# One fused two-layer kernel: attention matrices computed inside the scan, softmax inside the routed loop, a reordered stage between the layers, and products of ones on TensorE

## The chip, the cores and the metric

The kernel runs on one core of one Trainium2 chip. The time is device time of the whole program in microseconds (us). Before the change it is 533.42 us, the median of three runs (532.17 to 534.76).

## The reference, cut to what matters

Input x is (4, 256, 256) and a context is (4, 256, 128), all float32. Two layers follow each other; each adds a gated mixer and a gated mixture of experts to x:

```python
# layer 0, mixer: x += tanh(g) * mamba(ctx, layernorm(x))   scan over 256 positions, 256 channels, 16 states
# layer 0, experts: x += tanh(g) * (shared(n) / 2 + sum over 6 of 32 experts), n = layernorm(x)
# layer 1, mixer:
q = ctx @ Wq.T + bq ;  k = ctx @ Wk.T + bk          # (4, 256, 128)
att = softmax(q @ k.T, over keys)                    # (4, 256, 256)
x += tanh(g) * (applied to layernorm(x))             # row i of x's block times att, 256 by 256
# layer 1, experts: x += tanh(g) * (gated experts, 2 of 16, and a shared one), n = layernorm(x)
```

The q, k and the softmax of layer 1 read only the context and weights, so they don't depend on anything that layer 0 computes. The attention is applied along the 256 features of the normed x: for each of 8 tiles of 128 rows, the tile is transposed (2 transpositions of 128x128) and multiplied with attT of its batch.

## The kernel before, in words

The 1024 rows are 8 tiles of 128 rows (index j, NT = 8). The five engines each run one instruction stream in order and wait for each other by semaphores. In order of time the stages are:

1. Preparation of the scan (0 to about 55 us).
2. The scan in two halves p = 0 and p = 1 (about 57 to 173 us), 16 steps each, one per state. Per step PE broadcasts one row of B and one of C into PSUM (`broadcast_b`, L1125; `broadcast_c`, L1131), ScalarE (ACT) copies B to SBUF (L916) and makes two decays (L920), GpSimd (POOL) makes two inflows (L753), VectorE (DVE) runs two scans (L1589) and two products (L1597), and PE adds the products up (`ysum`, L1137). `broadcast_b` is two steps ahead. The first half is a hardware loop of two steps on each engine (`two_steps`, L1166, on PE), the second is written out, and there ACT and PE also do early parts of the first expert layer between steps. PSUM banks 0 and 7 are not in use in the first half.
3. Normalisation and routing of layer 0 (about 173 to 214 us).
4. The routed loop of layer 0: 79 tiles of 128 gathered rows. Per tile PE transposes the rows (`rows_in`, L1403), multiplies (`up`, L1412), transposes the hidden rows (`hidden_in`, L1426) and multiplies (`down`, L1438); ACT copies the transposed rows (L1050) and makes the hidden activation (L1059); DVE copies (L1902, L1904) and scales the result (`y_out`, L1887); SP stores y to DRAM; POOL gathers ahead into a ring of 38 slots (L820). POOL then brings the results back to their rows: of 6 choices k of each tile j, k < DIRECT = 4 are gathered with an add straight into xs (L837) and k = 4, 5 into free ring slots (L845), which DVE adds (`add_choice`, L1741).
5. Between the layers: once the last y is made (L1305 waits for it), PE transposes Wq, Wk and the router (L1307, L1309), computes q and k (L1315), and the 8 tiles of scores (L1324) pass through DVE's maximum (L1787), ACT's exponential (L1007), DVE's reciprocal and scaling (L1792, L1794), PE's transposition (L1332) and ACT's copy (L1012). Then a pipelined stage of 10 steps (`combine_step`, L1752) takes each tile j through: add of choice 5, statistics, deviation (L963), normed tile (L1624), two transpositions (`turn`, L1236), copy (L969), attention product (`attend`, L1257), add to xs (L1738), statistics and norm again, transpositions, copy and router product (`router_logits`, L1247). For 3 <= j < 7 PE also does half a product of the shared expert (`shared_gate_up`, L1266).
6. Routing of layer 1 (about 438 to 461 us), its routed loop of 31 tiles (to about 514 us), and the last adds and stores (to 531.6 us).

Of the kernel before, what the change touches and what calls it, by code (L numbers as in the profile page):

```python
# [11 lines left out]
ACT = mybir.ActivationFunctionType  # L12
# [133 lines left out]
class AttentionSemaphores:  # L146


    def __init__(self, new):
# [4 lines left out]
        self.e_psum = new("e_psum")  # L154
        self.neg_made = new("neg_made")
# [17 lines left out]
class NormSemaphores:  # L173


    def __init__(self, new):
        self.early_xn_out = new("early_xn_out")
        self.early_var = new("early_var")
# [8 lines left out]
class Layer:  # L187


    def __init__(self, i, done, slot_done, fetch_done, direct, spare, E, K, tiles, s, rows, y_rows, logits, cut, above, chosen, key,  # L190
# [6 lines left out]
        self.spare = spare  # L197
# [18 lines left out]
def flamingo_two_layer_kernel(nc, io, out):  # L216
# [26 lines left out]
    MAIN, MID, LATE = 26, 5, 7  # L243
    RING = MAIN + MID + LATE
    HELD = 19
    DIRECT = 4
    SPARE0 = 46
    assert TILES1 <= MAIN + MID

    with ExitStack() as stack:  # L250
# [39 lines left out]
        eps = sb("eps", [P, 1])  # L290
        wq = sb("wq", [P, P])
# [24 lines left out]
        ln_v = sb("ln_v", [P, 4, CH], on=r1a)  # L316
        r1a.close()
# [68 lines left out]
        sb("xn_gap", [P, 3584], on=r3g)  # L386
# [5 lines left out]
        hold5 = sb("hold5", [P, 7680], on=r3)  # L392
# [23 lines left out]
        att_max = sb("att_max", [P, 2 * B], on=r3)  # L416
# [3 lines left out]
        r3h = ExitStack()  # L420
        xg_late = sb("xg_late", [P, LATE, DM + E0], on=r3h)
        r3h.close()
        xnT = sb("xnT", [P, 2, T], on=r3)
# [6 lines left out]
        r3h = ExitStack()  # L430
        att = sb("att", [P, 2, L], on=r3h)
        r3h.close()
# [3 lines left out]
        qT = sb("qT", [P, T], on=r3e)  # L436
        kT = sb("kT", [P, T], on=r3e)
        r3e.close()
        r3e = ExitStack()
        tile_hot = sb("tile_hot", [P, NT, K0, TILES0], F16, on=r3e)  # L440
        r3e.close()
        hold4 = sb("hold4", [P, 2 * T], on=r3c)
# [5 lines left out]
        yt = sb("yt", [P, R, DM], on=r3)  # L448
        r3.close()
# [18 lines left out]
        for i, (E, K, tiles, H) in enumerate(((E0, K0, TILES0, H0), (E1, K1, TILES1, H1))):  # L468
# [3 lines left out]
                direct=(DIRECT, 0)[i], spare=(SPARE0, 2)[i], E=E, K=K, tiles=tiles, s=LayerSemaphores(semaphore, i),  # L472
# [16 lines left out]
        def ring_slot(ly, t):  # L489

            return ring[t % RING][:, 0:DM + ly.E]

# [13 lines left out]
        def choice_slot(ly, j, k):  # L506

            return ring[(ly.spare + choice_fetch(ly, j, k) - ly.tiles) % RING][:, 0:DM]

        def choices_added(ly, j, k):  # L510

            return (0, (K0 - DIRECT) * NT)[ly.i] + choice_fetch(ly, j, k) - ly.tiles + 1
# [4 lines left out]


        norm_order = [("moe0", j) for j in range(NT)]
        COMBINE_STEPS = NT + 2  # L520

        def combine_norms(j):

# [1416 lines left out]
```

## Time and profile before

| What | Value |
|---|---|
| Median of the runs | 533.42 us |
| The profiled execution's own time | 533.65 us |
| Its span, first to last instruction | 531.6 us |
| Mean granted TensorE clock, share of 2.4 GHz | 0.885 |
| Busy: PE, DVE, ACT, POOL | 431.5, 347.8, 236.5, 295.0 us |

The page cuts the span into 40 slices of 13.3 us. A digit is the busy share in tenths; the line PEclk gives the granted clock in tenths, so 9 is at or near 2.4 GHz and 5 is 1.2 GHz. In a timeline a row is: start, duration, engine, line, operation, output and input, count, and in square brackets how long the engine had been idle and what released it.

### The profile page before, as it was taken

How to read it: one execution, taken by the hardware profiler on the slowest of the kernel's cores; microseconds unless marked ns; L12 is line 12 of the kernel's file. 1: busy time of each engine (PE TensorE's matmuls, PEld its weight loads, DVE VectorE, ACT ScalarE, POOL GpSimd, SP SyncE). 2: the span in 40 equal slices, each digit the busy share in tenths (PEclk: the TensorE clock that was granted, in tenths of full speed). 3: DMA queues.
4: the chain of work that ended last, by engine and by line, in shares of the span. 5: the costliest groups of instructions: out<-in, count | busy, mean ns of one | idle time of the engine just before them, and what ended most of it. 6: DMA issues, size and time to landing. Idle time of an engine off the chain costs nothing.

```text
span 531.6 us, 8778 instructions
## 1 busy us (share of the span) xinstructions
PE 431.5 (81%) x1933; PEld 294.1 (55%) x1933; DVE 347.8 (65%) x943; ACT 236.5 (44%) x585; POOL 295.0 (55%) x281
## 2 busy tenths in 40 slices
PE   3994576676689989899999999999658885799960
PEld 3431122232243647799999999996335552488840
DVE  3868899999999895344444444443655338666672
ACT  2265555554655463455555555553622132155420
POOL 5106687765765113777777788887610006477373
PEclk9976599998999997899999999999955556899995
DMA  7977899900100109566666677777980000266564
GB/s 183 226 176 164 208 338 338 340 25 0 40 1 0 40 2 261 137 194 184 189 190 185 191 150 141 141 141 157 315 289 30 20 21 0 50 168 187 158 173 143
DMA packets 79524, 78.34 MB, mean 147 GB/s; under 512 B 11102, under 2 KB 74936, under 8 KB 79480
## 3 DMA queue, kind: packets, MB, share of 16 engines
q1 hardware_dynamic: 68056, 53.46, 33.6%
q0 software_dynamic: 11424, 24.37, 20.4%
q8 instruction: 18, 0.29, 0.2%
q14 instruction: 26, 0.21, 0.1%
HBM read 45.34 MB, written 32.46 MB: 146 GB/s over the span
## 4 chain that ended last, share of the span: by engine, by line
PE 53%; DVE 11%; issue 5%; DMA 2%; ACT 2%; POOL 2%; POOLq 1%; DVEq 0%; SPq 0%; ACTq 0%
PE bank L1418 9%; PE bank L1444 6%; PE bank L1445 6%; PE bank L1422 5%; PE bank L1408 5%; PE bank L1432 3%; PE bank L1262 3%; PE bank L1448 2%; PE bank L1270 2%; PE bank L1253 2%; PE bank L1285 2%; DVE slot_hot L1862 2%; DVE state L1589 2%; PE bank L1244 2%; DVE prod L1597 1%
## 5 line engine op out<-in xcount | busy, mean ns | idle before, releaser
L820 POOL DMA_INDIRECT xg<-xn_rows,tok_of x81 | 76.9, 949 | 38.6 <-issue 21.6
L753 POOL TENSOR_TENSOR inflow<-du,b_sb 128x512 f32<-128x512 f32 x64 | 79.7, 1269 | 32.3 <-ACT b_sb L916 32.2
L1891 DVE TENSOR_SCALAR yt<-bank,wcol 128x256 f32<-128x256 f32 x110 | 53.0, 482 | 46.2 <-PE bank L1445 45.5
L1589 DVE TENSOR_TENSOR_SCAN state<-bank,inflow 128x512 f32<-128x512 f32 x64 | 74.9, 1212 | 2.2 <-POOL inflow L753 2.2
L1050 ACT COPY xgT<-bank 128x256 f32<-128x256 f32 x110 | 41.0, 373 | 66.5 <-PE bank L1408 66.5
L1059 ACT ACTIVATE hidT<-bank,b1T 88x128 f32<-88x128 f32 x158 | 48.9, 358 | 42.9 <-PE bank L1432 42.9
L1140 PE MATMUL bank<-prod,ident 128*128 128x512 f32 x128 | 63.1, 617 | 0.0
L920 ACT ACTIVATE bank<-delta,a_neg 128x510 f32<-128x510 f32 x64 | 44.0, 690 | 39.6 <-DVE state L1589 39.2
L1418 PE MATMUL bank<-w,xgT 128*128 x316 | 61.4, 318 | 0.0
L837 POOL DMA_INDIRECT xs<-y_rows,row_i x32 | 49.3, 1541 | 9.8 <-issue 8.8
L1418 PEld LDWEIGHTS bank<-w,xgT 128*128 128x128 f32 x316 | 48.4, 194 | 0.1
L1444 PE MATMUL bank<-w,hidT 88*128 x158 | 47.5, 382 | 0.0
L1445 PE MATMUL bank<-w,hidT 89*128 x158 | 47.2, 379 | 0.0
L845 POOL DMA_INDIRECT xg<-y_rows,row_i x32 | 30.7, 960 | 18.2 <-SPq L688 8.5
L1597 DVE TENSOR_TENSOR prod<-state,bank 128x512 f32<-128x512 f32 x64 | 40.5, 676 | 0.0
L1902 DVE COPY wcol<-xg 128x1 f32 x81 | 12.5, 154 | 40.4 <-PE bank L1418 25.6
L1134 PE MATMUL bank<-bcp,eye 128*128 128x512 bf16 x32 | 12.9, 402 | 29.2 <-DVE prod L1597 29.2
L1408 PE MATMUL bank<-ident,xg 128*128 128x128 f32 x162 | 31.7, 277 | 3.8 <-DMA xg<-xn_rows,tok_of 2.1
L1140 PEld LDWEIGHTS bank<-prod,ident 128*128 128x128 f32 x128 | 24.2, 196 | 18.5 <-issue 15.9
L787 POOL TENSOR_TENSOR sh_tanh<-sh_tanh,sh_gate 128x512 f32<-128x512 f32 x2 | 2.5, 1261 | 54.5 <-ACT sh_tanh L1024 54.5
L1445 PEld LDWEIGHTS bank<-w,hidT 89*128 89x128 f32 x158 | 30.1, 190 | 4.2
L1422 PE MATMUL bank<-wgu,xgT 128*128 x124 | 32.0, 380 | 0.0
(249 smaller groups left out, 808.7 us busy)
## 6 DMA issues: line engine op xcount, KB each, us to landing
y_rows<-yt SPq DMA_DIRECT2D x110, 128.0 KB
y_rows<-ctxT SPq DMA_DIRECT2D x26, 512.0 KB, 7.4
w<-in_L_ffn_rw SPq DMA_DIRECT2D x8, 1408.0 KB, 11.8
wgu<-in_L_ffn_Wg SPq DMA_DIRECT2D x4, 512.0 KB, 7.9
wgu<-in_L_ffn_Wu SPq DMA_DIRECT2D x4, 512.0 KB, 7.7
wd<-in_L_ffn_Wd SPq DMA_DIRECT2D x2, 1024.0 KB, 8.9
xn_rows<-xn SPq DMA_DIRECT2D x12, 128.0 KB, 1.7
xg<-xn_rows,tok_of POOLq DMA_INDIRECT x81
```

Of the source, the lines that this page charges most:

```text
L753: pool.tensor_tensor(inflow[:, slot, h], du[:, h, cols(p)], b_sb[:, slot], ALU.mult).then_inc(s.inflow_made, 1)
L820: pool.indirect_dma_start(ring_slot(ly, t), None, ly.rows, bass.IndirectOffsetOnAxis(ap=tok_of[:, t:t + 1], axis=0)).then_inc(lp.gathered[ ...
L837: pool.indirect_dma_start(xs[:, j, :], None, ly.y_rows, rows, compute_op=ALU.add).then_inc(lp.acc_in[j], 16)
L1059: act.activation(hidT[0:HH, t % 2, k], bank[0:HH, 4 + t % 2, k * P:(k + 1) * P], ACT.Relu, bias=b1T[0:HH, k, bass.ds(e, 1)]).then_inc(lp.h ...
L1140: pe.matmul(bank[:, Y_BANK[p][h]], ident[:], prod[:, slot, h], start=False, stop=stop).then_inc(s.y_summed, 1)
L1408: mm = pe.transpose(bank[:, t % 2, k * P:(k + 1) * P], ring_slot(ly, t)[:, k * P:(k + 1) * P], ident[:])
L1418: mm = pe.matmul(bank[:, 2 + t % 2, 0:H0], xgT[:, t % 2, k], w1[:, bass.ds(e, 1), k, :], start=k == 0, stop=k == 1)
L1422: mm = pe.matmul(bank[:, 2 + t % 2, 0:2 * H1], xgT[:, t % 2, k], w[:, bass.ds(e, 1), k, :], start=k == 0, stop=k == 1)
L1444: pe.matmul(dst, hidT[0:HH, t % 2, 0], w2[0:HH, bass.ds(e, 1), 0, :], start=True, stop=False)
L1445: mm = pe.matmul(dst, hidT[0:HH + 1, t % 2, 1], w2[0:HH + 1, bass.ds(e, 1), 1, :], start=False, stop=True)
L1589: dve.tensor_tensor_scan(state[:, h], bank[:, DECAY_BANK[h]], inflow[:, slot, h], 0.0, ALU.mult, ALU.add).then_inc(s.scanned, 1)
L1891: dve.tensor_scalar(yt[:, t % R, :], bank[:, 6 + t % 2, 0:DM], wcol[:, t % 4:t % 4 + 1], None, ALU.mult).then_inc(lp.y_made, 1)
```

## The change

- Attention matrices. PE's first half of the scan is written out, and behind `ysum` of step i it calls `attention_matrices(i)`: at i = 3 the transpositions of Wq, Wk and the router, at i = 5 to 8 one of the four q and k products, at i = 9 to 12 the scores of one batch, in banks 0 and 7. ACT's first half is written out too, and behind its step i it copies what these made, one step later in number: at i = 4, 6 to 9 and 10 to 13. PE waits for the last copy ahead of the second half. The five loads that this needs move ahead of the w1 loads on SP.
- Softmax. In layer 0's routed loop every fourth tile from t = 6 on carries one part: DVE the maximum (t = 6 + 4n), ACT the exponential (7 + 4n), DVE the scaling (8 + 4n), PE the two transpositions and ACT their copy (10 + 4n), for n = 0 to 7. DVE folds the gate into the matrix and subtracts gate / 256, so that the attention can be applied to the raw x, without its mean, and rstd multiplies the result.
- The stage between the layers. Raw xs is transposed and attended at once; the first norm's statistics run beside it. The second norm is applied by ACT. ACT's square-root table is loaded at the loop's end.
- Fetches. DIRECT is 2: choices 2 to 5 are gathered, 16 adding gathers become plain ones, and DVE adds choices 2, 3 and 4 in wide adds. The ring is 30 slots in layer 0 and 23 in layer 1 (MAIN 18), HELD is 10. Layer 1's first choice is one wide add.
- Products of ones. `keep_busy(40)` on PE ahead of the stage and `keep_busy(4)` behind each transposition of raw x; nothing reads their result.

```diff
+            for i in range(2, DS):
+                step(0, i, i // 2, i % 2)
+                if i == 4:
+                    act.wait_ge(a.wqkT_psum, 1)
+                    act.copy(flat(wqkT, 2 * P), bank[:, 7, 0:2 * P]).then_inc(a.wqkT_made, 1)
+                    act.copy(flat(router1, 2 * E1), bank[:, 7, 2 * P:2 * P + 2 * E1]).then_inc(a.wqkT_made, 1)
+                if 6 <= i < 10:
+                    c = i - 6
+                    act.wait_ge(a.qk_psum, c + 1)
+                    act.activation((qT, kT)[c // 2][:, cols(c % 2)], bank[:, (0, 7)[c % 2]], ACT.Identity,
+                                   bias=bqk[:, c // 2:c // 2 + 1]).then_inc(a.qk_made, 1)
+                if 10 <= i < 10 + B:
+                    b = i - 10
+                    act.wait_ge(a.e_psum, b + 1)
+                    act.copy(flat(att, 2 * L, b * 2 * L), bank[:, (0, 7)[b % 2]]).then_inc(a.e_copied, 1)
...
+            for i in range(DS - 2):
+                broadcast_b(0, i + 2, (i + 2) // 2, i % 2)
+                broadcast_c(0, i + 1, (i + 1) // 2, 1 - i % 2)
+                ysum(0, i, i % 2)
+                attention_matrices(i)
...
+            def keep_busy(times):
+                for _ in range(times):
+                    pe.matmul(bank[:, 0, 2 * P:4 * P], ones16[:], ones16[:].unsqueeze(1).to_broadcast([P, 2, P]),
+                              start=True, stop=True)
...
+                    pe.wait_ge(lp.y_made, layers[0].tiles)
+                    pe.wait_ge(a.attT_made, 2 * B)
+                    keep_busy(40)
+                    for i in range(STAGE):
+                        j2 = i - 2
+                        if i < NT:
+                            pe.wait_ge(lp.added, choices_added(layers[0], 4 + i + 1))
+                            if i >= 2:
+                                pe.wait_ge(a.raw_made, i - 1)
+                            for k in range(2):
+                                mm = pe.transpose(bank[:, 1 + i % 2, k * P:(k + 1) * P], xs[:, i, k * P:(k + 1) * P], ident[:])
+                            mm.then_inc(a.raw_psum, 1)
+                            keep_busy(4)
+                        if j2 >= 0:
+                            pe.wait_ge(norm.normed, NT + j2 + 1)
...
+                        if i < NT:
+                            attend(i)
+                        if j2 >= 0:
+                            router_logits(ly, j2)
+                            if 3 <= j2 < 7:
+                                shared_gate_up(0, (j2 - 3) // 2, (j2 - 3) % 2)
...
+            def stage_step(i):
+                j1, j2 = i - 1, i - 2
+                if i < NT:
+                    add_choices(layers[0], K0 - 1, i, i + 1, 4 + i)
+                    dve.wait_ge(lp.added, choices_added(layers[0], 4 + i + 1))
+                    i_stats = norm_stats(i)
+                if 0 <= j1 < NT:
+                    j1_rstd = norm_rstd("attention", j1)
+                if j2 >= 0:
+                    j2_rstd = norm_rstd("moe1", j2)
+                if i < NT:
+                    norm_var(i, i_stats)
+                if j2 >= 0:
+                    dve.wait_ge(s.dve_step, j2_rstd)
+                    dve.scalar_tensor_tensor(shift1[:, j2:j2 + 1], meanvar[:, j2, 0:1], -1.0, rstd[:, j2:j2 + 1],
+                                             ALU.mult, ALU.mult).then_inc(norm.shifted, 1)
+                if 0 <= j1 < NT:
+                    dve.wait_ge(s.dve_step, j1_rstd)
+                    dve.wait_ge(a.att_psum, j1 + 1)
+                    dve.scalar_tensor_tensor(xs[:, j1, :], bank[:, 5 + j1 % 2, 0:L], rstd[:, j1:j1 + 1], xs[:, j1, :],
+                                             ALU.mult, ALU.add).then_inc(a.x3_made, 1)
+                    dve.wait_ge(a.x3_made, j1 + 1)
+                    j1_stats = norm_stats(j1)
+                    norm_var(j1, j1_stats)
```

In ACT's stage step i the order is: normed tile i - 2, copy of raw tile i, deviation of tile i, copy of the transposed tile i - 2, deviation of tile i - 1.

## Rows read from the trace of the kernel before

**Rows 1.** The page: chain that ended last by engine; granted clock in 40 slices, tenths.

```profile
PE 53%; DVE 11%; issue 5%; DMA 2%; ACT 2%; POOL 2%; POOLq 1%; DVEq 0%; SPq 0%; ACTq 0%
...
PEclk9976599998999997899999999999955556899995
```

**Rows 2.** Windows: length, busy of PE, PEld, DVE, ACT, POOL (instructions), granted clock, DMA, GB/s.

```profile
374.00:384.00 10.00, 7.80 (x32) 3.94 (x32) 7.72 (x26) 6.42 (x23) 6.36 (x8) 1.00 1.06 346
384.00:388.50 4.50, 0.01 (x2) 0.04 (x1) 4.07 (x14) 1.95 (x3) 2.74 (x3) 0.65 1.12 373
388.50:437.00 48.50, 39.36 (x102) 24.13 (x102) 20.43 (x74) 10.20 (x33) 0.00 (x0) 0.50 0.22 75
```

**Rows 3.** Timeline of one step and the next in the scan's first half.

```profile
84.72 2.33 DVE L1589 TENSOR_TENSOR_SCAN state<-bank,inflow 128x512 f32<-128x512 f32 x2
...
87.19 0.69 ACT L920 ACTIVATE bank<-delta,a_neg 128x510 f32<-128x510 f32 x1 [0.44 <-DVE state L1589]
87.82 0.58 ACT L916 COPY b_sb<-bank 128x512 f32<-128x512 f32 x1
88.15 2.33 DVE L1589 TENSOR_TENSOR_SCAN state<-bank,inflow 128x512 f32<-128x512 f32 x2
...
88.63 1.88 PE L1140 MATMUL bank<-prod,ident 128*128 128x512 f32 x4
...
90.34 0.38 PE L1128 MATMUL bank<-bcp,eye 128*128 128x512 bf16 x1
...
91.57 1.22 DVE L1589 TENSOR_TENSOR_SCAN state<-bank,inflow 128x512 f32<-128x512 f32 x1
```

**Rows 4.** Timelines of ACT and DVE where ACT waits for PE in the second half.

```profile
155.10 0.21 ACT L954 COPY b1T<-bank 88x64 f32<-88x64 f32 x1 [1.13 <-PE bank L1228]
156.34 0.59 ACT L916 COPY b_sb<-bank 128x512 f32<-128x512 f32 x1 [1.03 <-PE bank L1128]
...
158.37 2.45 DVE L1589 TENSOR_TENSOR_SCAN state<-bank,inflow 128x512 f32<-128x512 f32 x2 [0.53 <-POOL inflow L753]
```

**Rows 5.** Timeline of one tile of layer 0's routed loop, PE.

```profile
281.27 0.38 PE L1408 MATMUL bank<-ident,xg_late 128*128 128x128 f32 x2
...
281.49 0.76 PE L1418 MATMUL bank<-w,xgT 128*128 x4
...
283.18 0.38 PE L1408 MATMUL bank<-ident,xg_late 128*128 128x128 f32 x2
```

**Rows 6.** Timeline between the layers: last y, transpositions, q and k, softmax, adds, last fetch.

```profile
367.38 0.48 DVE L1891 TENSOR_SCALAR yt<-bank,wcol 128x256 f32<-128x256 f32 x1 [0.61 <-PE bank L1445]
...
368.01 0.30 PE L1307 MATMUL bank<-ident,wq 128*128 128x128 f32 x1 [0.67 <-DVE yt L1891]
...
369.25 3.70 PE L1315 MATMUL bank<-ctxT,wqkT 128*128 128x512 f32 x8 [0.61 <-DVE router L1783]
...
370.42 0.69 ACT L1000 ACTIVATE qT<-bank,bqk 128x512 f32<-128x512 f32 x1 [4.35 <-PE bank L1315]
...
377.06 0.48 ACT L1007 ACTIVATE att<-bank,att_neg 128x256 f32<-128x256 f32 x1
...
383.44 3.43 DVE L1750 TENSOR_TENSOR xs<-xs,xg 128x256 f32<-128x256 f32 x10
...
386.31 1.04 POOL L845 DMA_INDIRECT xg<-y_rows,row_i  x1 [0.30 <-issue]
```

**Rows 7.** Timelines of the pipelined stage, PE and DVE, and its last router product.

```profile
409.51 2.07 PE L1262 MATMUL bank<-attT,xnT 128*128 128x256 f32 x4 [0.46 <-ACT xnT L969]
...
412.14 0.43 DVE L1612 BATCH_NORM_STATS2 stats<-xs 128x6 f32<-128x256 f32 x1
412.60 0.18 DVE L1616 BATCH_NORM_AGGREGATE meanvar<-stats 128x2 f32<-128x6 f32 x1
...
436.63 1.04 PE L1253 MATMUL bank<-router,xnT 128*128 128x16 f32 x4 [0.46 <-ACT xnT L969]
```

**Rows 8.** The page's groups: count, busy us, mean ns of POOL's adding fetch.

```profile
L837 POOL DMA_INDIRECT xs<-y_rows,row_i x32 | 49.3, 1541 | 9.8 <-issue 8.8
```

More of the change, by code:

```diff
@@ L187, with __init__ @@
 class Layer:
-    def __init__(self, i, done, slot_done, fetch_done, direct, spare, E, K, tiles, s, rows, y_rows, logits, cut, above, chosen, key,
+    def __init__(self, i, done, slot_done, fetch_done, direct, E, K, tiles, s, rows, y_rows, logits, cut, above, chosen, key,
                  row_i, tile_i, slot_i, tile_h, slot_f):
@@ L936, in _ @@
                 step(0, i, 0, i)
-            with act.Fori(1, DS // 2) as m:
-                for i in range(2):
-                    step(0, 2 * m + i, m, i)
+            for i in range(2, DS):
[13 more added lines that the diff above has]
+                    act.copy(flat(att, 2 * L, b * 2 * L), bank[:, (0, 7)[b % 2]]).then_inc(a.e_copied, 1)
             for i in range(DS):
@@ L1080, in _ @@
                 hidden_out(ly.tiles - 1)
+                if ly.i == 0:
+                    act.activation(att_neg[:, 0:1], eps[:], ACT.Sqrt)
         @block.tensor
@@ L1734, in _, with add_choices @@
                 add_base(ly0, j)
-            def add_attention(i):
-                dve.wait_ge(a.att_psum, i + 1)
-                dve.scalar_tensor_tensor(xs[:, i, :], bank[:, 5 + i % 2, 0:L], gates[:, 1:2], xs[:, i, :],
-                                         ALU.mult, ALU.add).then_inc(a.x3_made, 1)
-            def add_choice(ly, j, k):
-                t = choice_fetch(ly, j, k)
-                dve.wait_ge(lp.gathered[t % R], fetch_count(ly, t, 1))
-                if k == ly.direct:
-                    if k:
+            def add_choices(ly, k, j0, j1, added):
+                slots = choice_slots(ly, k)
+                last = choice_fetch(ly, j1 - 1, k)
+                for t in range(max(choice_fetch(ly, j0, k), last - R + 1), last + 1):
+                    dve.wait_ge(lp.gathered[t % R], fetch_count(ly, t, 1))
+                if k == ly.direct and k:
+                    for j in range(j0, j1):
@@ L1913, in _ @@
                         y_out(t - 2)
+                    if ly.i == 0:
+                        softmax_part(t)
                 y_out(ly.tiles - 2)
                 y_out(ly.tiles - 1)
[L1917 to L1919 removed]
+            add_choices(layers[1], 0, 0, NT, 0)
+            for j in range(NT):
+                add_choices(layers[1], 1, j, j + 1, 1 + j)
 _OUT = ((4, 256, 256), "float32")
```

342 lines of the change are left out of this document (172 added, 170 removed).

## The prediction

> **What bounds the kernel now.** I read the page first. The chain that ended last lies on PE for 53% and on DVE for 11%, and the line of the granted clock has one long low stretch, six slices of about 13 us each, around 380 to 455 us [rows 1]. The windows explain it: PE is busy 7.80 of 10 us at clock 1.00 up to 384 us, has nothing from 384.0 to 388.5, and then works 48.5 us at 0.50, the 1.2 GHz level, though it is busy 39.36 of them [rows 2]. A busy PE there is a slow PE. Then three timelines. In the scan a step takes 3.43 us (scans start at 84.72, 88.15, 91.57) and DVE has no gap: it is the bound, while PE and ACT have slack [rows 3]. In layer 0's routed loop a tile takes 1.91 us (281.27 to 283.18) and PE's instructions touch [rows 5]. Between the layers everything waits for everything: from the end of the last y, 367.38 + 0.48 = 367.86, to the end of the last router product, 436.63 + 1.04 = 437.67, pass 69.8 us [rows 6, 7]. The change works on all three.
>
> The profiled execution took 533.65 us with a span of 531.6; the median of the runs is 533.42, so the sum needs no scaling.
>
> **Part 1, attention matrices in the scan: +12.4 us.** PE's new work looks hidden. A q or k product takes about a quarter of the four in 3.70, 0.9 us [rows 6], and PE's work in a step is over at about 0.38 behind 90.34, a good microsecond ahead of the next products. But ACT's new copy stands in its queue behind step i, and waits for a product that PE issues behind `ysum(i - 1)`. Take DVE's scan of step t to start at 0 (84.72). ACT is done with its decays for step t + 1 shortly after 3.10 and then at once copies B for step t + 2 (87.82) [rows 3]. PE's sums of step t start only at 88.63, behind DVE's products, and PE is free for the new product at 90.34, which is 5.62. ACT's queue is in order, so the B copy of step t + 2 now waits: product begins 5.62, ACT can start 1.17 later (369.25 to 370.42, [rows 6]), its activation holds it 0.63 (the spacing 87.19 to 87.82, [rows 3]), so B is copied at 7.42 instead of 3.10. From a B copy to the scan that needs its inflow take 2.03 us (156.34 to 158.37, [rows 4]): the scan of t + 2 starts at 9.45 instead of 6.85. That is 2.60 us late. The scan of t + 1 isn't touched, so each pair of steps costs it once: ACT's steps 6 to 13 are four pairs, 10.4 us. The scores have the same columns as a q product (two of 256 for one of 512) and a copy about 0.1 shorter, within that. ACT's step 4 waits for the transpositions; those and their copies took 368.01 to 369.25, 1.24 us [rows 6], so 5.62 + 1.24 + 2.03 = 8.89, 2.0 late. Sum 12.4. The scan already shows this chain once: ACT idle 1.13 us for PE's `b1T` product, then a late B copy, and DVE's scan 0.53 us late [rows 4]. Bounds: 0, if the slack of 1.7 us between B copy and scan (91.57 - 87.82 - 2.03) and an earlier PE absorb it; 9 x 2.6 = 23.4, if each touched step pays alone. I take 12.4. The earlier loads are five small ones, due at about 73 us, and cost nothing; the w1 loads behind them are due at 214. Writing the loops out: 0, since the steps of the second half, written out already, have the same length.
>
> **Part 2, softmax in the routed loop: +1.8 us.** PE has no gap there, so each added pair of transpositions costs its 0.22 (281.27 to 281.49): 8 x 0.22 = 1.8 [rows 5]. ACT's exponential (0.48 alone, [rows 6]) stands ahead of the copy of the next tile's rows; that copy is wanted a tile time after its transpositions, so it has over 1 us. The maximum and the scaling on DVE, some 0.4 and 0.8 us, lie behind `y_out` of the same tile and lean on the same slack. If that cover were gone each group would cost one exponential, 0.5 to 0.7 us, 5 in all. Lower end 0 (matmul times don't shrink), taken 1.8. The ring of 30 doesn't reach the PE: fetches stay 29 tiles ahead.
>
> **Part 3, between the layers: -35.8 us.** The q, k and softmax work leaves. What is late next is DVE: behind the last y it adds choices 2 to 4, 24 tiles. Ten single adds took 3.43, 0.34 each [rows 6], so at most 8.2; wide instructions save a fixed part, and with at most 0.1 a tile 6.2 is the least. I take 7.2, so the stage's first add starts at 367.86 + 7.2 = 375.1. PE fills part of that with 40 products of ones: one bf16 product of 512 columns takes 0.38 with its drain [rows 3], so one of 256 in a packed row of them at most 0.19 and about 0.11 without the drain, by estimate; I take 0.11, 4.3 us.
>
> Are the fetches there? POOL's adding fetch takes 1.54 + 0.30 us [rows 8], a plain one 0.95 + 0.30. Sixteen adding fetches become plain, so its queue shrinks by 16 x 0.59 = 9.4 us, of which the smaller ring gives back up to 5, since the last tiles' fetches now wait for slots. The last fetch began at 386.31 [rows 6]; it now begins at 379 to 382 and lands ahead of step 7, at about 391.
>
> The stage with PE at 2.4 GHz: the path of tile 0 is add 0.34, transpositions with handoff 0.5, copy 0.4, attention product 1.2 (2.07 at 1.2 GHz, [rows 7], halved, with its drain), add to xs 0.5, statistics 0.46 (412.14 to 412.60), variance and deviation 0.6, reciprocal and shift behind step 2's own add and statistics 1.2, normed tile 0.45, transpositions 0.5, copy 0.4, router 0.45: 7.0 us. After that a step is DVE's: add 0.34, statistics 0.46, small ones 0.4, attention add 0.5, statistics 0.46, variance 0.1, 2.3 us in all. ACT's five instructions need 1.7 plus handoffs and fit. Where PE has half a shared product its own sum is longer: transpositions 0.22 twice, ones 4 x 0.11, attention 0.86, router 0.44, half product 0.86, together 3.0, with a wait 3.1. So tiles 1 to 3 come 3 x 2.3 later, 4 and 5 come 2 x 3.1, 6 and 7, whose steps have no attention product, 2 x 2.3: 375.1 + 7.0 + 6.9 + 6.2 + 4.6 = 399.8.
>
> The clock decides this. PE is idle from about 372.3 to 375.4, and a gap of 4.5 us cost it its clock last time [rows 2]. I expect it to fall there or in the first steps more often than not, and to come back within them, since a low clock makes PE the bound of the stage and its products follow each other without a gap, as in the scan's start. Steps 0 and 1 would then take some 2 us more: end 401.9. That is 437.67 - 401.9 = 35.8 us less. Ends: 399.8 with no fall, 418.9 with a low clock to the end (below).
>
> In the gap before 388.5 PE's last work were the softmax's transpositions, up to 384.0, and the clock was at 0.50 by 386 [rows 1, 2]. The Trainium skill says in "TensorE: Matmul & The Clock Gate", Part 4, that a transposition doesn't count as PE being busy for the clock; this speaks against a stage whose steps begin and end with transpositions, and for the second rival. By it the transpositions add nothing and the attention product and the ones must hold the clock; the sum above rests on PE's times alone.
>
> **Part 4, the rest: 0.** Routing of layer 1 starts with the last router product on DVE as before. Layer 1's loop is PE's; the ring of 23 is not reached by PE. At the end the wide add of the first choice ends before the second choice's first rows land. Each within 1 us either way.
>
> **Sum.** 533.65 + 12.4 + 1.8 - 35.8 = 512.05, so 512.0 us.
>
> **The rivals.**
> 1. The scan doesn't pay (PE's product comes early enough, or a late B copy is absorbed by 1.7 us of slack). For it: PE's gap of about 1 us and ACT's idle time. Against: rows 4, where 1.13 us of ACT's waiting reached the scan. 512.0 - 12.4 = 499.6.
> 2. The clock stays at 1.2 GHz through the stage. For it: 48.5 us at 0.50 with PE busy 81% [rows 2]. Against: there half of the time were transpositions and weight loads with gaps, now every step has two products more of ones. Then PE sets the step: 0.44 + 0.86 + 0.44 + 1.72 + 0.88 = 4.3, with a half product 6.05; tile 0's path 11, and 11 + 3 x 4.3 + 2 x 6.05 + 2 x 3.9 = 43.8, end 418.9. 533.65 + 12.4 + 1.8 - 18.8 = 529.1.
> 3. The last choice's fetches pace the stage: weight loads run at 346 to 373 GB/s beside them [rows 2], and at 3 us each instead of 1.3 the last one lands about 393 and later rows hold DVE: 4 us, 516.
> 4. Slower than before: the softmax handoffs (DVE, ACT, DVE, PE, ACT) hold PE's loop, since each engine's queue is in order and PE has no gap to lose. A group that stops PE for two tile times costs 3.8 us, 8 of them 30.6 instead of 1.8: 540.8. It decides from (21.6 + 1.8) / 8 = 2.9 us a group. For it: a full queue on PE. Against: the parts are a tile or more apart, and every buffer has a tile's slack.
>
> **How the numbers follow.** Forecast 50% (its own range 506 to 518), rival 1 15%, rival 2 17%, rival 3 10%, rival 4 4%, anything else 4%. Leaving out a third of rival 1, more than half of rival 2 and rival 4 gives 499 to 526. Faster by over 0.5% (what a measurement of this kernel can tell from no change) has all but rival 4 and some of the rest: 0.93; within 0.5% 0.02, slower 0.05.
>
> **What would show it.** Part 1: scans of steps 5, 7, 9, 11 and 13 of the first half about 2 us or more late, DVE idle before them for POOL's inflow, ACT idle before the new copies for PE. Wrong, if steps stay at 3.43. Part 2: the loop's 79 tiles 1.8 us longer. Part 3: the first wide add to the last router product some 34 us, a granted clock at 1.00 in most of it; wrong if it reads 0.50 throughout, or if DVE waits for fetches. The whole is wrong if the scan is unchanged and the stage warm (499), or if the time is above 526.

## The result, and the profile after

The changed kernel takes **519.98 us** in the median of four runs (517.87 to 521.28), against 532.96 for the kernel before (532.17 to 534.76): a ratio of 0.975, 95% interval 0.971 to 0.979. It is faster, by 13.0 us where 21.4 were forecast. The profiled execution took 521.28 us with a span of 519.2, the longest of the four; that will matter below. The profiled execution of the kernel before is marked slow, but its 533.65 us and its mean granted clock of 0.885 lie among the fast ones measured later (532.02 to 534.44 us, 0.880 to 0.891), so the two profiles can be set side by side.

Where the time went, from the profiled executions of both kernels:

| Stretch | Before | After | Difference | Predicted |
|---|---|---|---|---|
| Start of the scan of step 15, first half | 108.70 | 123.48 | +14.8 | +12.4 |
| Layer 0's routed loop, first `up` to end of last y | 152.70 | 153.07 | +0.4 | +1.8 |
| End of last y to end of last router product | 69.81 | 40.36 | -29.5 | -35.8 |
| Routing and routed loop of layer 1 | 77.0 | 77.8 | +0.8 | 0 |
| Last y of layer 1 to start of last add | 12.30 | 14.32 | +2.0 | 0 |

The small rest, -0.9 us, lies between the scan and the loop and behind the last add; the spans differ by 12.4.

The page of the changed kernel: the chain that ended last, the granted clock in 40 slices, and the group of DVE's scans; the last line is the same group on the page of the kernel before.

```profile
PE 45%; DVE 12%; issue 5%; DMA 5%; POOL 2%; POOLq 2%; ACT 1%; DVEq 0%; SPq 0%; ACTq 0%
...
PEclk9985598999989999799999999999996986999975
...
L1654 DVE TENSOR_TENSOR_SCAN state<-bank,inflow 128x512 f32<-128x512 f32 x64 | 75.7, 1209 | 15.4 <-POOL inflow L773 15.4
...
L1589 DVE TENSOR_TENSOR_SCAN state<-bank,inflow 128x512 f32<-128x512 f32 x64 | 74.9, 1212 | 2.2 <-POOL inflow L753 2.2
```

The six slow slices in a row of [rows 1] (5 5 5 5 6 8) now read 9 6 9 8 6 9: one 6 is left in the stage between the layers, and what follows it belongs to the stage's end and the routing of layer 1. PE's share of the chain fell from 53% to 45%. New is DVE's idle time ahead of the scans, 15.4 us for POOL's inflow, where the page of before has 2.2. DMA's share of the chain rose from 2% to 5%.

**The scan.** DVE's timeline, the scans of steps 3 to 7 (a row "x2" is both scans of a step).

```profile
67.45 2.33 DVE L1654 TENSOR_TENSOR_SCAN state<-bank,inflow 128x512 f32<-128x512 f32 x2
70.87 2.33 DVE L1654 TENSOR_TENSOR_SCAN state<-bank,inflow 128x512 f32<-128x512 f32 x2
76.08 2.45 DVE L1654 TENSOR_TENSOR_SCAN state<-bank,inflow 128x512 f32<-128x512 f32 x2 [1.70 <-POOL inflow L773]
79.62 2.33 DVE L1654 TENSOR_TENSOR_SCAN state<-bank,inflow 128x512 f32<-128x512 f32 x2
87.11 2.45 DVE L1654 TENSOR_TENSOR_SCAN state<-bank,inflow 128x512 f32<-128x512 f32 x2 [3.99 <-POOL inflow L773]
```

ACT's timeline of the same stretch.

```profile
73.59 0.37 ACT L961 COPY wqkT<-bank 128x256 f32<-128x256 f32 x1 [3.10 <-PE bank L1215]
...
84.42 0.69 ACT L966 ACTIVATE qT<-bank,bqk 128x512 f32<-128x512 f32 x1 [5.16 <-PE bank L1224]
85.00 0.58 ACT L936 COPY b_sb<-bank 128x512 f32<-128x512 f32 x1
```

Steps were 3.43 us apart [rows 3]. Now ACT stands for 3.10 us before its copy of the transposed weights and for 5.16 before the first q, with the B copy behind it in its queue. DVE's scan comes late by what POOL's inflow comes late. That is the forecast mechanism. It is larger at step 7, and the windows of the same stretch show why (length, busy of PE, PEld, DVE, ACT and POOL, granted clock, DMA, GB/s):

```profile
78.00:80.00 2.00, 0.24 (x2) 0.22 (x3) 2.00 (x4) 0.71 (x2) 1.67 (x2) 1.00 1.00 345
80.00:82.00 2.00, 2.00 (x5) 0.95 (x4) 2.00 (x3) 0.00 (x0) 0.00 (x0) 0.73 1.00 342
82.00:84.00 2.00, 2.00 (x3) 0.33 (x1) 1.13 (x2) 0.00 (x0) 0.00 (x0) 0.50 1.00 336
```

PE had been busy for 0.24 of 2.00 us, since the delayed step 5 left it without products; then its clock read 0.50 just when the sums and the first q product were due. The sums took 2.68 us instead of the 1.88 of [rows 3], the q product 1.91 instead of the 1.02 of the next one, together 1.7 us more. The stall fed itself.

**Between the layers.** DVE's timeline from the last y.

```profile
381.44 0.48 DVE L1959 TENSOR_SCALAR yt<-bank,wcol 128x256 f32<-128x256 f32 x1 [0.60 <-PE bank L1510]
...
382.00 2.03 DVE L1817 TENSOR_TENSOR xs<-xs,xg_late 128x1792 f32<-128x1792 f32 x1
384.16 0.42 DVE L1813 TENSOR_TENSOR xs<-xs,xg_extra 128x256 f32<-128x256 f32 x1
384.72 2.29 DVE L1817 TENSOR_TENSOR xs<-xs,xg 128x2048 f32<-128x2048 f32 x1
393.49 2.36 DVE L1817 TENSOR_TENSOR xs<-xs,xg 128x2048 f32<-128x2048 f32 x1 [6.48 <-DMA xg<-y_rows,row_i]
395.96 0.43 DVE L1813 TENSOR_TENSOR xs<-xs,xg 128x256 f32<-128x256 f32 x1
```

POOL's timeline beside it.

```profile
382.21 2.63 POOL L865 DMA_INDIRECT xg<-y_rows,row_i  x1 [0.30 <-SPq L708]
385.15 2.68 POOL L865 DMA_INDIRECT xg<-y_rows,row_i  x1 [0.30 <-SPq L708]
```

The adds themselves take 2.03 + 0.42 + 2.29 + 2.36 = 7.1 us, the 7.2 of the forecast. But DVE waits 6.48 us for the rows of choice 4, so the stage's first add starts 14.0 us behind the last y. Look at what the two long fetches stand beside: each begins within a wide add of DVE and ends 0.8 us behind that add's end, so that it takes 2.63 and 2.68 us instead of 0.95. The second is the last fetch of choice 4; issued from 385.15 to 387.83, it landed at about 393.4.

PE's timeline over the gap, into the stage.

```profile
382.02 4.53 PE L1325 MATMUL bank<-ones 128*128 128x256 bf16 x40 [0.62 <-issue]
396.44 0.69 PE L1385 MATMUL bank<-ident,xs 128*128 128x128 f32 x2 [9.89 <-DVE xs L1813]
...
397.78 1.92 PE L1333 MATMUL bank<-attT,xgT 128*128 128x256 f32 x4
...
421.66 0.62 PE L1318 MATMUL bank<-router,xnT 128*128 128x16 f32 x4 [0.46 <-ACT xnT L1041]
```

The same stretch in windows.

```profile
382.00:391.00 9.00, 4.53 (x40) 3.84 (x40) 4.74 (x3) 0.00 (x0) 7.57 (x5) 1.00 0.79 217
391.00:396.40 5.40, 0.00 (x0) 0.00 (x0) 2.79 (x2) 0.00 (x0) 3.11 (x3) 0.55 1.11 318
396.40:401.90 5.50, 5.46 (x19) 4.26 (x20) 3.62 (x14) 1.43 (x5) 3.10 (x4) 0.51 1.12 318
401.90:422.30 20.40, 19.31 (x119) 15.03 (x118) 13.99 (x58) 12.89 (x37) 0.00 (x0) 1.00 0.61 182
```

The ones end at 386.55; the clock (last figure but two of a window) falls in PE's gap and comes back at about 402, and 20 us of the stage run at 1.00 where [rows 2] had 48.5 us at 0.50. From its first add, 395.96, to the end of the last router product, 422.28, the stage takes 26.3 us; the forecast had 24.7 + 2 = 26.7. Its size was right, its start was not.

**The end.** POOL's timeline at layer 1's last fetches.

```profile
502.52 3.05 POOL L865 DMA_INDIRECT xg_mid<-y_rows,row_i  x1 [0.30 <-SPq L708]
505.88 0.95 POOL L865 DMA_INDIRECT xg_mid<-y_rows,row_i  x1 [0.31 <-issue]
```

DVE's wide add of layer 1's first choice runs from 502.46 to 504.75. The fetch beside it takes 3.05 us, and the fetches and adds behind it wait for it: from the last y to the last add pass 14.3 us instead of 12.3.

### The profile page after: what moved, and what is told of

It reads as the page before. It is cut to its first block, busy times and chain, and to the rows that moved or that the text cites. A ratio compares the mean times of both kernels' runs of the same rounds, so it can differ in the third digit from the quotient of the medians.

```text
span 519.2 us, 8778 instructions
## 1 busy us (share of the span) xinstructions
PE 415.4 (80%) x2005; PEld 290.5 (56%) x2005; DVE 350.8 (68%) x931; ACT 238.9 (46%) x600; POOL 291.6 (56%) x281
## 4 chain that ended last, share of the span: by engine, by line
PE 45%; DVE 12%; issue 5%; DMA 5%; POOL 2%; POOLq 2%; ACT 1%; DVEq 0%; SPq 0%; ACTq 0%
PE bank L1475 8%; PE bank L1509 6%; PE bank L1510 6%; PE bank L1479 5%; PE bank L1465 4%; PE bank L1491 3%; DMA xg<-y_rows,row_i 2%; PE bank L1513 2%; PE bank L1356 2%; DVE state L1654 2%; PE bank L1333 1%; DMA y_rows<-yt 1%; DVE slot_hot L1930 1%; DVE prod L1662 1%; PE bank L1182 1%
## 5 line engine op out<-in xcount | busy, mean ns | idle before, releaser
L1654 DVE TENSOR_TENSOR_SCAN state<-bank,inflow 128x512 f32<-128x512 f32 x64 | 75.7, 1209 | 15.4 <-POOL inflow L773 15.4
L1475 PE MATMUL bank<-w,xgT 128*128 x316 | 60.2, 313 | 0.0
L1475 PEld LDWEIGHTS bank<-w,xgT 128*128 128x128 f32 x316 | 47.3, 190 | 0.1
L865 POOL DMA_INDIRECT xg<-y_rows,row_i x28 | 29.9, 1068 | 17.5 <-SPq L708 12.4
L1182 PEld LDWEIGHTS bank<-prod,ident 128*128 128x128 f32 x128 | 25.4, 199 | 18.5 <-issue 15.6
L1970 DVE COPY wcol<-xg 128x1 f32 x80 | 12.3, 154 | 34.4 <-PE bank L1475 20.6
L1176 PE MATMUL bank<-bcp,eye 128*128 128x512 bf16 x32 | 13.1, 409 | 23.7 <-DVE prod L1662 23.2
L1170 PE MATMUL bank<-bcp,eye 128*128 128x512 bf16 x32 | 13.2, 412 | 21.8 <-ACT b_sb L936 21.8
L1491 PE MATMUL bank<-ident,hid 128*88 128x128 f32 x158 | 30.2, 273 | 0.0
## 6 DMA issues: line engine op xcount, KB each, us to landing
y_rows<-ctxT SPq DMA_DIRECT2D x26, 512.0 KB, 6.9
wgu<-in_L_ffn_Wg SPq DMA_DIRECT2D x4, 512.0 KB, 8.7
wgu<-in_L_ffn_Wu SPq DMA_DIRECT2D x4, 512.0 KB, 8.7
```

The costliest lines, as they stand in the source:

```text
L1182: pe.matmul(bank[:, Y_BANK[p][h]], ident[:], prod[:, slot, h], start=False, stop=stop).then_inc(s.y_summed, 1)
L1475: mm = pe.matmul(bank[:, 2 + t % 2, 0:H0], xgT[:, t % 2, k], w1[:, bass.ds(e, 1), k, :], start=k == 0, stop=k == 1)
L1491: mm = pe.transpose(bank[0:HH, 4 + t % 2, k * P:(k + 1) * P], hid[:, t % 2, k * HH:(k + 1) * HH], ident[:])
L1654: dve.tensor_tensor_scan(state[:, h], bank[:, DECAY_BANK[h]], inflow[:, slot, h], 0.0, ALU.mult, ALU.add).then_inc(s.scanned, 1)
```

## The experiments

Each is the changed kernel with the edit shown. "Last y to router" is the time from the end of layer 0's last y to the end of the last router product in the profiled execution; "stage" is from its first add to the same end.

| Kernel | Median us | Ratio to before (95%) | First add behind last y | Stage | Last y to router |
|---|---|---|---|---|---|
| the change | 519.98 | 0.971 to 0.979 | 14.0 | 26.3 | 40.4 |
| copies later | 504.38 | 0.943 to 0.953 | 10.9 | 26.1 | 37.0 |
| narrow adds | 515.94 | 0.964 to 0.973 | 9.0 | 25.8 | 34.8 |
| no ones | 519.14 | 0.970 to 0.980 | 10.7 | 26.1 | 36.9 |
| loads later | 517.96 | 0.965 to 0.977 | 7.7 | 28.2 | 35.8 |
| 125 ones | 522.00 | 0.973 to 0.989 | 10.7 | 27.3 | 37.9 |
| softmax turned 5x | 525.74 | 0.980 to 0.996 | 10.6 | 26.2 | 36.7 |
| copies later, narrow, no ones, first time | 502.02 | 0.935 to 0.950 | 9.0 | 26.7 | 35.8 |
| copies later, narrow, 40 ones, first time | 499.37 | 0.932 to 0.947 | 9.0 | 25.7 | 34.7 |
| copies later, narrow, no ones, again | 500.40 | 0.937 to 0.941 | 9.0 | 26.7 | 35.7 |
| the same, 40 ones, again | 500.40 | 0.937 to 0.941 | 9.4 | 25.9 | 35.3 |
| the same, 75 ones | 499.43 | 0.935 to 0.939 | 9.1 | 24.7 | 33.8 |
| the same, 75 ones, loads later | 498.22 | 0.932 to 0.937 | 9.0 | 24.7 | 33.7 |

**1. ACT's copies one step later.** The loop over states stays; only the steps behind which ACT copies move by one.

```diff
-                if i == 4:
+                if i == 5:
-                if 6 <= i < 10:
-                    c = i - 6
+                if 7 <= i < 11:
+                    c = i - 7
-                if 10 <= i < 10 + B:
-                    b = i - 10
+                if 11 <= i < 11 + B:
+                    b = i - 11
```

> The changed kernel (520.0 us), only ACT's copies of the attention matrices stand behind its scan step i + 1 instead of i. Theory (an in-order queue blocked early): ACT no longer waits for a product that PE can issue only behind the sums of the step before, so all 14.8 us that the first half of the scan grew by go, the steps are 3.43 us again, and the time is 505 to 506.5. Rival (PE's own extra work, 0.9 us a step, or the loops being written out, lengthens the steps): the scans stay near 4.65 us a step and the time within 1 us of 520.

Measured 504.38 us (502.89 to 505.9), 15.6 less, a little below the 505 to 506.5 of the theory. DVE's scans and ACT's queue in this kernel:

```profile
81.28 2.33 DVE L1654 TENSOR_TENSOR_SCAN state<-bank,inflow 128x512 f32<-128x512 f32 x2
84.70 2.33 DVE L1654 TENSOR_TENSOR_SCAN state<-bank,inflow 128x512 f32<-128x512 f32 x2
```

```profile
83.64 0.69 ACT L940 ACTIVATE bank<-delta,a_neg 128x510 f32<-128x510 f32 x1 [0.43 <-DVE state L1654]
84.42 0.69 ACT L966 ACTIVATE qT<-bank,bqk 128x512 f32<-128x512 f32 x1
85.00 0.58 ACT L936 COPY b_sb<-bank 128x512 f32<-128x512 f32 x1
```

The steps are 3.43 us again, all 16 of them, and the q copy has no idle time before it. PE's products were never the cost: the same products in the same places are free. What cost 14.8 us was the place of ten copies in an in-order queue. The other 0.8 us of the 15.6 are not from the scan.

**2. Narrow adds.** The same sums, 256 columns at a time.

```diff
-                    dve.tensor_tensor(xs[:, j0:j1, :], xs[:, j0:j1, :], at, ALU.add).then_inc(lp.added, 1)
+                    for j in range(j0, j1):
+                        ins = dve.tensor_tensor(xs[:, j, :], xs[:, j, :], at[:, j - j0, :], ALU.add)
+                    ins.then_inc(lp.added, 1)
```

> The changed kernel, only the wide adds of DVE (1792 or 2048 columns) are made as 7 or 8 adds of 256 columns behind the same waits. Theory (a wide add holds up POOL's fetch for its whole length): the fetches of 2.63, 2.68 and, at the end, 3.05 us take 0.95 again; the last row of choice 4 lands some 3.4 us earlier, the narrow add itself costs 0.4 us more, and at the end 2.1 less 0.4 come back: 515.0 to 516.5. Rival (the weight loads beside the fetches set when they land, the long fetches are a matter of how POOL is recorded): 519.5 to 521.5.

Measured 515.94 us (514.65 to 516.86), 4.0 less, though DVE has more to do. Its timeline and POOL's:

```profile
384.43 2.44 DVE L1818 TENSOR_TENSOR xs<-xs,xg_late 128x256 f32<-128x256 f32 x7
387.00 0.42 DVE L1813 TENSOR_TENSOR xs<-xs,xg_extra 128x256 f32<-128x256 f32 x1
387.56 5.70 DVE L1818 TENSOR_TENSOR xs<-xs,xg 128x256 f32<-128x256 f32 x16
393.36 0.42 DVE L1813 TENSOR_TENSOR xs<-xs,xg 128x256 f32<-128x256 f32 x1
```

```profile
385.35 0.99 POOL L865 DMA_INDIRECT xg<-y_rows,row_i  x1 [0.30 <-SPq L708]
386.65 1.04 POOL L865 DMA_INDIRECT xg<-y_rows,row_i  x1 [0.31 <-SPq L708]
```

POOL's fetches beside the adds take 0.99 to 1.15 us, and DVE finds all rows of choice 4. The adds take 8.6 us instead of 7.1 without their wait, and still the stage starts 9.0 us behind the last y instead of 14.0. (In three other kernels with the same wide adds, experiments 3, 5 and 6, it starts 10.6 to 10.7 us behind; against those the gain is 1.7.) At the end, last y to last add is 12.7 us instead of 14.3. The theory holds in both places.

**3. No products of ones.** Both calls of `keep_busy` are left out.

```diff
-                    keep_busy(40)
-                            keep_busy(4)
```

> The changed kernel without any product of ones. Theory (they bring the clock back inside the stage): the stage runs at 1.2 GHz throughout, PE sets its steps, 40 us instead of 26.3 from the first add to the last router product, so 530 to 534. Rival (the attention products alone bring the clock back, or the clock doesn't matter where DVE sets the step): 519 to 523.

Measured 519.14 us (516.95 to 520.89), within the interval of the full change. My theory falls, by over 10 us: the ones don't keep the stage at 2.4 GHz. The windows of this kernel:

```profile
383.00:394.00 11.00, 0.00 (x0) 0.00 (x0) 7.39 (x5) 0.00 (x0) 9.47 (x6) 0.61 0.91 244
394.00:399.50 5.50, 4.37 (x12) 2.98 (x13) 3.63 (x15) 1.42 (x5) 3.07 (x4) 0.54 1.10 338
399.50:419.80 20.30, 17.63 (x95) 12.69 (x94) 14.14 (x61) 12.60 (x37) 0.95 (x1) 1.00 0.77 221
```

PE is idle for 11 us, starts at 1.2 GHz, and is back at 2.4 GHz 5.5 us into the stage; up to there it had only transpositions and attention products. PE is busy 17.63 of the last 20.30 us there. So the size of the stage is not the ones' doing but that of the rest of the change, with 1.2 GHz only in its first steps, as in the change itself.

**4. Weight loads later.** SP's loads for layer 1 wait until DVE has added choice 4.

```diff
                     sp.wait_ge(lp.y_psum, ly.done + ly.tiles)
+                    sp.wait_ge(lp.added, choices_added(layers[0], 4))
```

> The changed kernel, only SP issues the loads of layer 1's expert weights behind DVE's add of choice 4 instead of behind the last product of layer 0's loop. Theory (their traffic delays the landing of the last fetches): the last row of choice 4 lands about 2 us after its issue instead of 5.6, the stage starts 3 to 4 us earlier, 516 to 517. Rival (only POOL's order and the wide adds set it): 519.5 to 521; more than 521 if the loads, which then end about 18 us later, or the stores of the normed rows behind them, become late for layer 1.

Measured 517.96 us (513.83 to 518.64): 2.0 less, between the two expectations, and its interval overlaps the change's. With the loads away, DVE doesn't wait for choice 4 and the first add starts 7.7 us behind the last y, although three fetches are still held up beside the wide adds (1.72, 2.67 and 2.12 us). Experiments 1, 3, 5 and 6, which have the loads and the same wide adds, start 10.6 to 10.9 us behind, so the loads are worth some 3 us at this place. But the second add then waits 3.37 us for the rows of choice 5, and from the last y to the router product only 1.1 us of the 3 are left against experiment 3. So the late landing had two causes: the slow issue and the loads beside it.

**5. The softmax's transpositions five times over** (32 pairs more; same results).

```diff
-                            for k in range(2):
+                            for k in [k for _ in range(5) for k in range(2)]:
                                 mm = pe.transpose(bank[:, 4 + t % 2, (2 + k) * P:(3 + k) * P],
```

> The changed kernel with the two softmax transpositions of each of the 8 groups issued five times over in the routed loop (the same result written again), so 32 pairs more. Theory of part 2 (the loop is PE's, each pair costs its 0.22 us): 32 x 0.22 = 7.0 us, 527.0. Rival (PE's order hides them behind waits for ACT and DVE): under 2 us more, 520 to 522.

Measured 525.74 us, 5.8 more than the change; the loop, from its first `up` at 228.45 to the end of the last y at 390.04, is 161.6 us instead of 153.1, 8.5 more. Of these 1.5 are the loop's start: here its first `up` took 1.25 us, at a low clock, in the change 0.76. The other 7.0 are 32 x 0.22. The loop is PE's, to the last transposition. The whole grew by less than the loop, 5.3 us between the two profiled executions: in the change's own, the stage's first add started 14.0 us behind the last y, here 10.6.

**6. More ones: 125 ahead of the stage.**

```diff
-                    keep_busy(40)
+                    keep_busy(125)
```

> The changed kernel with 125 products of ones ahead of the stage instead of 40: at 4.53 us for 40 that is 14.2 us, until the stage's first add, so PE never idles there. What a warm start of the stage is worth: the prediction put 2 us on a low clock in steps 0 and 1, which gives 518.0 here against 520.0. Rival: DVE sets the stage's length even with a low clock at its start, then 519.5 to 520.5 with a clock at 1.00 in the stage from its first step on.

Measured 522.0 us (518.31 to 522.33): no gain, rather a loss, though its interval overlaps the change's. PE's timeline in the profiled execution, which was its shortest at 518.31 us:

```profile
382.13 13.81 PE L1325 MATMUL bank<-ones 128*128 128x256 bf16 x125 [0.62 <-issue]
395.77 0.38 PE L1385 MATMUL bank<-ident,xs 128*128 128x128 f32 x2
...
396.62 1.13 PE L1333 MATMUL bank<-attT,xgT 128*128 128x256 f32 x4
```

The clock is at 1.00 all through, the attention product takes 1.13 us instead of 1.92, and from the first transposition to the last router product PE needs 24.2 us instead of 25.8. But the first add ended at 393.12, and its transposition stood behind the ones until 395.77, 2.65 us. The 1.7 us of a warm start were paid for and more.

**7. Together.** Experiments 1 and 2 in one kernel, first without and with the ones:

> The changed kernel with ACT's copies one step later, the wide adds as adds of 256 columns, and no products of ones. Theory: the three causes are independent. From 504.4 us (copies later, wide adds, ones) the first add of the stage comes 9.0 us behind the last y as in the run of narrow adds, instead of 10.9: -1.9; the end, between the last y of layer 1 and the last add, is 1.7 shorter as in that run; the missing ones cost nothing: 500.8, 500 to 502. Rival: in this shorter gap PE idles only some 9 us without the ones, but 4.5 with them, and the ones hold the clock: then this run is 1 to 2 us slower than the same with ones.

> As the run before it in this call, but with the products of ones. Theory (ones are worth nothing where DVE sets the step): within 0.5 us of it, 500.3 to 501.3. Rival (the shorter gap lets the ones hold TensorE's clock): 499 to 499.8, and the granted clock stays at 1.00 between the last y and the stage.

Measured 502.02 us (500.05 to 503.63) without and 499.37 (498.07 to 500.57) with. The causes add up about as expected. The second figure is the one of the rival, but its other sign, a clock that stays up, failed: it read 0.72 in the stage's first 6 us. And 2.65 us between the two was more than the profiled stages showed (26.7 and 25.7); in the profile without ones the last y already came 3.4 us later (369.38 against 366.01), ahead of any product of ones. So both ran again, with two more: 75 ones instead of 40, so that PE's gap is nearly closed and PE not held up, and that with the loads later.

> Copies later, narrow adds, no products of ones, timed again beside the next three, since the first pair differed by 2.65 us in the medians (502.02 without, 499.37 with ones) but by only 1.06 us in the profiled stage (26.71 against 25.65 from its first add to the end of the last router product). Theory: the ones are worth about 1 us in this shorter gap and the rest was chance, at other places where the clock was low or not: 500.4 to 501.5. Rival: the whole 2.65 belongs to the ones: 502.

> Copies later, narrow adds, 40 products of ones and 4 behind each transposition. Theory (ones worth about 1 us): 499.4 to 500.4, 1 us below the run without. Rival (worth nothing, as with the wide adds): equal to it within 0.5 us. Rival (worth 2.65): 2 to 3 us below it.

> Copies later, narrow adds, 75 products of ones ahead of the stage instead of 40. At 13.81 us for 125 they take 8.3 us, and the stage's first add starts 9.0 behind the last y, so PE idles under 1.5 us and isn't held up. Theory: the stage starts at full clock and is 24.2 us from its first transposition to the last router product, as with 125 ones, instead of 25.2: 1 us below the run with 40. Rival (a short low stretch is hidden by DVE): equal to the run with 40 within 0.5 us.

> As the run before it, and layer 1's weight loads wait for the add of choice 4. Theory: with narrow adds DVE doesn't wait for fetches any more ahead of the stage, so the loads cost it little: within 0.7 us of the run before it. Rival (fetches of choice 5 that land beside the loads hold steps of the stage, DVE waits for DMA in it): 1 to 2 us less. A third way: the loads of layer 1's first expert end later and its first product waits: 1 us or more slower.

Without ones 500.40 us, with 40 of them 500.40: worth nothing that can be measured, and the first pair's difference was chance. That is the rival of the second expectation, equal within 0.5 us. Two windows of each of the three, about from the last y to the stage's start and over its first steps; without ones:

```profile
366.00:376.00 10.00, 0.66 (x2) 0.29 (x2) 9.29 (x27) 0.00 (x0) 6.65 (x7) 0.64 0.93 255
376.00:382.00 6.00, 5.08 (x14) 3.61 (x14) 3.63 (x14) 2.08 (x7) 2.90 (x3) 0.50 1.10 330
```

With 40:

```profile
366.00:376.00 10.00, 4.76 (x42) 4.06 (x43) 9.16 (x26) 0.00 (x0) 7.14 (x7) 0.98 0.87 233
376.00:382.00 6.00, 5.49 (x26) 3.93 (x24) 4.13 (x17) 2.07 (x7) 2.90 (x3) 0.75 1.10 321
```

With 75:

```profile
366.00:376.00 10.00, 9.38 (x79) 7.88 (x79) 8.95 (x26) 1.31 (x2) 7.29 (x8) 1.00 0.83 229
376.00:382.00 6.00, 4.54 (x27) 3.12 (x26) 5.22 (x20) 1.87 (x6) 3.48 (x4) 1.00 1.12 315
```

The stage follows the clock: 26.7, 25.9 and 24.7 us. With 40 ones PE is idle 5.2 us ahead of the stage and its clock falls in the first steps; with 75 it is idle 1.1 us and the clock stays. The medians, 500.40 and 499.43, differ as the stages do, but their intervals overlap, so the gain of about 1 us is seen in the profiles and not proven by the times. The same holds for the loads later, 498.22: it is 1.2 us less, where the theory had at most 0.7, but from the last y to the router product it is as long as without (33.7 and 33.8 us), so the rival, fetches that hold the stage, isn't seen. In its profile the last y already came 0.5 us earlier (367.05 against 367.59), before the loads could matter. Whether anything of the 1.2 us is real stays open.

The last kernel is the best one measured: 498.22 us (497.28 to 499.46), 6.6% below the kernel before and 21.8 us below the change.

## Why the prediction was right, and where it wasn't

The direction was right and 519.98 lies in the range of 499 to 526, but 8 us above the forecast of 512.0. That is outside the forecast's own range of 506 to 518. That the wider range holds it is luck in part: its upper end was put there for a low clock through the stage, and what came was a late start of the stage and a dearer scan. The prediction's own sign against part 3, "if DVE waits for fetches", came true, and "some 34 us" from the first wide add to the last router product were 40.3.

**Part 1, the scan: mechanism right, size 12.4 against 14.8.** The step "PE's product, ACT's copy, B copy, inflow, scan" is what the trace shows, and experiment 1 proves it. The pair cost of 2.60 was measured as 2.53, 2.45 and 2.43 for three pairs of steps (the scans of steps 7, 9, 11 and 13 start at 87.11, 96.50, 105.81 and 115.10, less 6.86 each), and the first delay of 2.0 as 1.8. The form was not quite the forecast's, where every second scan isn't touched: DVE stood 0.93 to 1.24 us before each of the scans of steps 8 to 14, as the odd and the even steps each run through the same chain. Two terms were mis-sized. The pair up to the scan of step 7 cost 4.2 (76.08 to 87.11): the sum counted PE's work at 2.4 GHz, but the stall thins PE out and its clock fell, which made sums and product 1.7 us longer. And a fifth interval, the scans of steps 14 and 15 behind ACT's last copy at i = 13, cost 1.5; the sum stopped at four pairs. Its bound below, that 1.7 us of slack absorb it (rival 1, 499.6), is out.

**Part 2, the softmax in the loop: right, and covered.** The loop grew by 0.4 us, not 1.8, because it began at full clock in this execution (1.00 over 226 to 230 us, and a first `up` of 0.76 us), while the loop of the kernel before began at a low one (0.59 over 214 to 218 us, a first `up` of 1.38 us). In experiment 3, whose loop is the same code and also began low, it took 154.6 us against the 152.7 of before, so the price is 1.9 us; experiment 5 gives the same, 161.6 less 7.0. Rival 4 (handoffs hold PE) is out: PE's instructions touch even at five times the transpositions.

**Part 3, between the layers: -29.5 against -35.8.** What came in as forecast: the adds' own 7.1 us, steps of 2.2 to 2.3 us on DVE and 3.1 with half a shared product, the clock falling ahead of the stage and coming back in its first steps, and the warm stage, 24.7 us in the forecast and 24.7 measured with 75 ones. What failed is one step: that the last fetch "now begins at 379 to 382 and lands ahead of step 7". I asked only when the fetches of the last choice would land, and took choice 4, the one before, as there. Its last fetch began at 385.15 and its rows came at about 393.4, so the term of 7.2 us from the last y to the stage's first add measured 14.0. The last fetch of all was late too. Counted from the last y it was forecast to begin 11 to 14 us behind; it began 17.8 behind (399.72), with narrow adds 13.2. But no step waited for it. Rival 3, at 10% and 516 us, had the right resource, fetches beside weight loads, with the wrong choice held up; it also lacked the second cause, that DVE's wide adds hold POOL's issue. The forecast counted wide adds as cheaper than narrow ones, which they are on DVE alone, by 1.5 us.

The size needs care, because the landing varies. In the profiles of experiments 3, 5 and 6, whose code is the same up to there but for the ones and the transpositions in the loop, the first add comes 10.6 to 10.7 us behind the last y, in the change's own profile 14.0. Of the 6.8 us missed, then, some 3.5 are there in each of these executions and 3.4 belong to this one, which was the longest of its four. POOL's and DVE's rows of experiment 6 show what differs.

```profile
381.91 0.95 POOL L865 DMA_INDIRECT xg<-y_rows,row_i  x1 [0.30 <-SPq L708]
383.16 1.80 POOL L865 DMA_INDIRECT xg<-y_rows,row_i  x1 [0.30 <-SPq L708]
...
382.12 2.03 DVE L1817 TENSOR_TENSOR xs<-xs,xg_late 128x1792 f32<-128x1792 f32 x1
...
388.62 2.29 DVE L1817 TENSOR_TENSOR xs<-xs,xg 128x2048 f32<-128x2048 f32 x1 [1.50 <-DMA xg<-y_rows,row_i]
```

These are the last two fetches of choice 4, as 382.21 and 385.15 are in the change's profile (behind them two of choice 5 go to `xg` as well, here at 385.26 and 388.25, there at 388.14 and 389.39). Here the first of them began 0.21 us ahead of the wide add and took 0.95; there it began 0.21 us behind the add's start and took 2.63, and the last one then met the next wide add. So the last issue ended 2.9 us behind the last y here and 5.9 there, and the rows followed 3.7 and 5.7 us later (388.62 - 384.96, 393.49 - 387.83). Experiments 3 and 5, and experiment 1 as well, go as experiment 6 does: the fetch before the last begins 0.03 to 0.4 us ahead of the add and takes 0.95. By these profiles a few tenths of a microsecond between two engines decide over some 3 us. That the landing itself took 2.0 us longer fits the loads, which the change's last fetch was issued behind (they start at 384.86) and experiment 6's mostly ahead of (384.06), and experiment 4 has at most 2.3 us without loads; it isn't shown by an experiment of its own.

**Rival 2, a low clock through the stage (529.1): out, but not for the reason I gave.** I leaned on the ones against it. Experiment 3 took them away and the clock was back at 1.00 from 399.5 all the same. What else differs from the stage of before is the order and amount of the work; which part of that raises the clock wasn't taken apart and stays open. The rule in "TensorE: Matmul & The Clock Gate" of the Trainium skill, Part 4, that a transposition doesn't count as busy, was not tested by itself either: no run has transpositions alone, as the steps in which the clock came back have attention products too.

**Part 4, the rest within 1 us: wrong at the end.** Routing and loop of layer 1 took 0.8 us more, within the bound. The end took 2.0 more, the same cause as in part 3: DVE's wide add beside POOL's fetch. Narrow adds give back 1.7 of them.

## What to carry to other kernels

When work is added to an engine that has slack, look at what stands behind the new instruction in that engine's queue and when its input will be ready; here one step's shift of ACT's copies was worth 15.6 us, more than everything else tried together (6.2). When an instruction is widened to save its fixed cost, ask what another engine does meanwhile: wide DVE adds beside POOL's fetches saved DVE 1.5 us and cost the kernel 4.0. Before one profile is compared with another, look at who came first where two engines meet: a fetch that began 0.21 us behind an add instead of 0.21 us ahead of it went with a stage that started 3.4 us later. Filler on PE shortened the stage only where it ended just before the real work: with 40 products the clock fell anyway, with 125 the work stood behind them in the queue, and with 75 the gain of about 1 us shows in the profile but not surely in the times.

## What the runs showed of the hardware

A DVE add of two SBUF tensors with 1792 or 2048 columns (2.03 and 2.29 us) holds up an indirect fetch that POOL begins while it runs: the fetch ends 0.8 us behind the add's end and takes up to 3.05 us instead of 0.95. A fetch that began before the add took its 0.95, with 0.21 us between them in experiment 6 (381.91 and 382.12) and 0.03 in experiment 3 (382.96 and 382.99). With adds of 256 columns each it stays at 0.99 to 1.15. "SBUF — State Buffer" in the Trainium skill, section "Who interferes with whom", says that a DVE instruction with two SBUF inputs contends with a GpSimd instruction that reads SBUF, and infers that descriptor generation isn't held by it. The trace agrees with the first as far as it goes: the adds have two SBUF inputs and the fetches take their row indices from SBUF. It goes against the inference for these indirect fetches, at 2.63 to 3.05 us instead of 0.95. Which part of a fetch is held, no run separates.

PE's clock came back from 1.2 to 2.4 GHz in the stage without any product of ones (0.54 over the first 5.5 us, then 1.00 for 20 us). With 40 ones ahead and PE idle for 5.24 us behind them it still fell, in the stage's first steps, as if the ones had not been there; with 75 and 1.08 us idle it stayed at 1.00.
